# Narrow cross attention: the sixteen-key value products made once for all batches instead of beside each batch

**Profiler page.** How to read it: one execution, slowest core, us unless ns; L and a number is a source line. 1 busy time by engine, 2 the same in 40 slices (tenths; PEclk the granted TensorE clock), 3 DMA queues, 4 the chain that set the end, 5 groups by cost and what they waited for, 6 DMA issues and landing times. The chain is left out here.

```text
span 3012.0 us, 51340 instructions
## 1 busy us (share of the span) xinstructions
PE 2706.9 (90%) x19376; PEld 1702.7 (57%) x19376; DVE 1878.8 (62%) x2536; ACT 1399.5 (46%) x2672; POOL 1042.2 (35%) x884
## 2 busy tenths in 40 slices
PE   7999997999989998899989877679988899899898
PEld 5999963466556647433346523236643555554687
DVE  3666646322258827444468779868944999996433
ACT  3333344122157747322257654557767566662223
POOL 1222210133226514000036400016601999991562
PEclk9999999999999999999999988899999999999999
DMA  4000004211110000200000000000011121113224
GB/s 160 22 24 24 17 7 147 90 46 46 56 51 2 2 23 2 88 1 0 0 23 2 16 0 0 0 23 2 2 43 38 60 83 70 72 48 115 64 88 151
DMA packets 77017, 128.96 MB, mean 43 GB/s; under 512 B 12112, under 2 KB 54736, under 8 KB 76304
## 3 DMA queue, kind: packets, MB, share of 16 engines
q1 hardware_dynamic: 67888, 101.78, 9.9%
q0 software_dynamic: 8928, 24.39, 2.5%
HBM read 107.40 MB, written 18.74 MB: 42 GB/s over the span
## 5 line engine op out<-in xcount | busy, mean ns | idle before, releaser
L3498 POOL TENSOR_TENSOR h<-ssm_u,ss_bc 128x1024 f32<-128x1024 f32 x88 | 205.8, 2360 | 0.0
L3461 ACT ACTIVATE ssm_p_h<-ss_delta,ss_decay 128x256 f32<-128x256 f32 x352 | 146.6, 464 | 123.9 <-DVE ctxT L3535 81.7
L3408 PE MATMUL ssm_p_y<-ctxT,ident 128*128 128x512 f32 x412 | 187.7, 595 | 0.0
L684 POOL TENSOR_TENSOR xw_prob<-xw_prob,xw_rsum 128x512 f32<-128x512 f32 x64 | 65.3, 1041 | 259.2 <-DVE xw_rsum L633 259.2
L3530 DVE TENSOR_TENSOR_SCAN ssm_p_h<-ssm_p_h,h 128x1024 f32<-128x1024 f32 x64 | 145.8, 2279 | 8.8 <-ACT ssm_p_h L3461 6.8
L3488 POOL TENSOR_TENSOR ctxT<-ctxT,ss_bc 128x1024 f32<-128x1024 f32 x50 | 117.5, 2358 | 19.6 <-DVE ctxT L3528 19.6
L3408 PEld LDWEIGHTS ssm_p_y<-ctxT,ident 128*128 128x128 f32 x412 | 76.5, 192 | 79.2 <-issue 78.5
L515 PE MATMUL xw_p_q<-h,xw_m_h 128*128 (+1 forms) x1024 | 118.6, 277 | 1.3 <-PEq L60 1.3
L3392 PE MATMUL ssm_p_h<-ssm_b_diagonal,ssm_uT 128*128 128x128 f32 x640 | 82.1, 283 | 41.7 <-DVE ctxT L3535 21.2
L515 PEld LDWEIGHTS xw_p_q<-h,xw_m_h 128*128 128x128 f32 x1024 | 115.5, 192 | 6.9 <-issue 6.9
L523 PE MATMUL xw_p_q<-xw_u,xw_vo_h 128*128 128x128 f32 x1024 | 117.1, 275 | 1.2 <-ACT xw_u L587 1.2
(11 more groups left out here) (878 smaller groups left out, 7235.1 us busy)
## 6 DMA issues: line engine op xcount, KB each, us to landing
ss_bc<-ss_bc_rows SPq DMA_DIRECT2D x24, 896.0 KB, 4.2
xw_ctx_rows<-in_ctx_rows SPq DMA_DIRECT2D x32, 256.0 KB, 2.6
ss_bc<-ss_bc_rows SPq DMA_DIRECT2D x8, 768.0 KB, 3.9
L3f_rows<-L3f_rows_out SPq DMA_DIRECT2D x16, 384.0 KB, 3.9
L0f_wg<-in_L_ffn_gate SPq DMA_DIRECT2D x9, 512.0 KB, 9.5
L0f_wu<-in_L_ffn_up SPq DMA_DIRECT2D x9, 512.0 KB, 9.4
L0f_wd<-in_L_ffn_down SPq DMA_DIRECT2D x9, 512.0 KB, 9.5
L0f_rows<-L0f_rows_out SPq DMA_DIRECT2D x16, 256.0 KB, 4.3
```

Source lines behind the costliest of these rows:

```text
L684: g.tensor_tensor(prob[:, n % 2, part, :], prob[:, n % 2, part, :], bcast(rsum[:, 1, part], 2, S2), ALU.mult).then_inc(sem["normed"], 1)
L3408: mm = pe.matmul(p_y[:, 2 * half:2 * half + 2, :].rearrange("p e t -> p (e t)"), k.ident[:, :], weighed[n % RING_W][:, ts(half, CH)], star ...
L3461: i = act.activation(out[:, ts(e, CT)], delta[:, e, ts(c, CT)], ACT.Exp, scale=decay[:, E4 * s + e:E4 * s + e + 1])
L3498: g.tensor_tensor(tiles(drive[n % RING]), u[:, c % 2, :, :], bcast(bcs[:, row_b(s), :], 1, E4), ALU.mult).then_inc(sem["driven_g"], 1)
```

**Starting point.**

| what | before |
|---|---|
| median of three executions | 3019.54 us |
| profiled execution, its own time / span | 3013.81 us / 3012.0 us |
| TensorE busy over the span | 2706.9 us (90%) |
| VectorE / ScalarE / GpSimd busy | 62% / 46% / 35% |
| L1 loop, 895 to 1010 us: TensorE busy | 112.92 of 115 us |
| the same stretch: VectorE / ScalarE / GpSimd | 97.73 / 87.69 / 72.07 us |
| transfers of 256 KB, issue to landing (median) | 2.6 us |

**Reference program.**

```python
y_dca = y[:, -DCA:, :]          # 16 rows
y_main = y[:, :-DCA, :]         # 112 rows
kv_dca = (y_dca @ Wkv_dca + bkv_dca).reshape(b, DCA, 2, H, HD)
k_dca = _ln(kv_dca[:, :, 0], kn_dca_w, kn_dca_b)
v_dca = kv_dca[:, :, 1]
q = _ln((x @ Wq + bq).reshape(b, s1, H, HD), qn_w, qn_b)
kv = jnp.concatenate([y_main @ Wk + bk, y_main @ Wv + bv], axis=-1)
...
ctx = _attn(qT, k.transpose(0, 2, 1, 3), v.transpose(0, 2, 1, 3))
...
ctx_dca = _attn(qT, k_dca.transpose(0, 2, 1, 3), v_dca.transpose(0, 2, 1, 3))
...
ctx = ctx + DCA_WEIGHT * ctx_dca
return ctx @ Wo + bo
```

**Modification.** The 16 dca context rows of all batches are gathered by GpSimd into one buffer (512 rows). Ahead of the loop TensorE multiplies them with the dca value weights in four products of 128 rows and 256 columns, which replace one filling product of 512 columns; ScalarE copies them to SBUF in two copies. As each product holds eight batches on different partitions, 32 transfers bring each batch's 16 rows to partitions 0 to 15. In the loop the value product has 256 columns, and ScalarE's second copy reads the transferred rows in SBUF. The scores of the first batch wait for the two copies, since the four products use the score banks.

```diff
--- before.py
+++ after.py
@@ -1388,13 +1388,15 @@
     with ExitStack() as ctx:
         k.prefix = f"{layer}x_"
         sem = semaphores(nc, ctx, k.prefix, "merged_keys merged merged_bias merged_out copied projected biased squared tallied logged inverse widened scaled ready out_bias "
-                                            "zeroed valued v_main v_copied q_spread scored maxed shifted exped summed recip normed "
+                                            "zeroed dca_gathered dca_made dca_copied valued v_main v_copied q_spread scored maxed shifted exped summed recip normed "
                                             "turned turned_read mixed mixed_read out_proj added biased_x" + PackedNorm.SEMS)
         s_w = nc.alloc_semaphore(k.prefix + "weights_loaded")
         s_o = nc.alloc_semaphore(k.prefix + "out_weights_loaded")
         s_c = nc.alloc_semaphore(k.prefix + "pick_loaded")
         s_h = nc.alloc_semaphore(k.prefix + "heads_loaded")
         s_k = nc.alloc_semaphore(k.prefix + "key_weights_loaded")
+        GROUP = P // DCA
+        s_d = [nc.alloc_semaphore(f"{k.prefix}dca_values_moved{g}") for g in range(B // GROUP)]
         pick = sb(k, ctx, "pick", [P, P])
         of_head = sb(k, ctx, "tally", [P, 2, 32])
         heads = sb(k, ctx, "heads", [P, 2, 4, P])
@@ -1418,7 +1420,10 @@
         prob = sb(k, ctx, "prob", [P, 4, 4, H2, S2])
         probT = sb(k, ctx, "probT", [P, H2, 4, 2, S])
         us = sb(k, ctx, "u", [P, 2, H2, P])
+        dca_made = sb(k, ctx, "dca_made", [P, B // GROUP, D])
+        dca_values = sb(k, ctx, "dca_values", [DCA, 2 * GROUP, D])
         nmax = sb(k, ctx, "nmax", [P, 2, 2, 4, H2])
+        dca_keys = us[:, :, :, :].rearrange("p u o t -> p (u o t)")
         rsum = sb(k, ctx, "rsum", [P, 2, 4, 2, 4, H2])
         shifts = [k.vec(L + n) for n in ("qn_b", "kn_b", "kn_dca_b")]
         p_sf = ps(k, ctx, "p_s", [P, 4, CH])
@@ -1483,6 +1488,13 @@
             sp.dma_start(own_rows[:, :], k.dram["own_rows"]).then_inc(s_h, 16)
             sp.dma_start(wo[:, :, :], k.dram[L + "Wo"].rearrange("(a p) f -> p a f", p=P)).then_inc(s_o, 16)
             sp.dma_start(wv[:, :, :], k.dram[L + "Wv"].rearrange("n p f -> p n f")).then_inc(s_o, 16)
+            for n in range(B):
+                g, j = n // GROUP, n % GROUP
+                if j == 0:
+                    sp.wait_ge(sem["dca_copied"], g // 2 + 1)
+                    if g >= 2:
+                        sp.wait_ge(sem["v_copied"], GROUP * (g - 1))
+                sp.dma_start(dca_values[:, n % (2 * GROUP), :], dca_made[DCA * j:DCA * j + DCA, g, :]).then_inc(s_d[g], 16)
 
         @block.tensor
         def _(pe):
@@ -1571,11 +1583,21 @@
                     pe.wait_ge(sem["shifted"], n)
                 else:
                     pe.wait_ge(sem["scaled"], EARLY)
+                    pe.wait_ge(sem["dca_copied"], B // GROUP // 2)
                 for o in range(H2):
                     for r in range(4):
                         mm = pe.matmul(p_s[:, r, o, :], qx[32 * r:32 * r + 32, n % 4, o, :, :].rearrange("p j t -> p (j t)"),
                                        kk[32 * r:32 * r + 32, o, ts(n, S2)], start=True, stop=True, skip_group_check=True)
                 mm.then_inc(sem["scored"], 1)
+
+            def values_of_dca():
+                pe.wait_ge(s_o, 32)
+                pe.wait_ge(sem["dca_gathered"], 1)
+                pe.wait_ge(sem["scaled"], 2)
+                for g in range(B // GROUP):
+                    mm = pe.matmul(p_sf[:, g // 2, ts(g % 2, D)], dca_keys[:, ts(g, P)], wv[:, 1, :], start=True, stop=True, skip_group_check=True)
+                    if g % 2 == 1:
+                        mm.then_inc(sem["dca_made"], 1)
 
             def values(n):
                 if n >= 1:
@@ -1584,7 +1606,7 @@
                     pe.wait_ge(ln.sem["rstd"], 1)
                     pe.wait_ge(s_o, 32)
                 pe.wait_ge(sem["logged"], tallied_before(n + 2))
-                pe.matmul(p_v[:, :], k.ctxT[:, ts(n, S2)], wv[:, :, :].rearrange("p n f -> p (n f)"), start=True, stop=True, skip_group_check=True).then_inc(sem["valued"], 1)
+                pe.matmul(p_v[:, 0:D], k.ctxT[:, ts(n, S2)], wv[:, 0, :], start=True, stop=True, skip_group_check=True).then_inc(sem["valued"], 1)
 
             def turn(n, units):
                 pe.wait_ge(sem["normed"], n + 1)
@@ -1672,7 +1694,7 @@
             pe.wait_ge(ln.sem["normed"], NCH)
             keep_warm(pe, k, p_tw[:, 0, :], 1)
             widen(2)
-            keep_warm(pe, k, p_tw[:, 0, :], 1)
+            values_of_dca()
             for n in range(-1, B + 3):
                 step(n)
 
@@ -1740,7 +1762,9 @@
                         act.wait_ge(sem["mixed"], m - 1)
                     act.copy(own(m, slice(0, P)), p_v[:, 0:D].rearrange("p (g j d) -> p g j d", j=2, d=HD)).then_inc(sem["v_main"], 1)
                     act.wait_ge(sem["v_main"], m + 1)
-                    act.copy(own(m, slice(0, DCA)), p_v[0:DCA, D:2 * D].rearrange("p (g j d) -> p g j d", j=2, d=HD)).then_inc(sem["v_copied"], 1)
+                    if m % GROUP == 0:
+                        act.wait_ge(s_d[m // GROUP], 16 * GROUP)
+                    act.copy(own(m, slice(0, DCA)), dca_values[:, m % (2 * GROUP), :].rearrange("p (g j d) -> p g j d", j=2, d=HD)).then_inc(sem["v_copied"], 1)
                 if within(n, 3, B + 3):
                     m = n - 3
                     act.wait_ge(sem["mixed"], m + 1)
@@ -1784,6 +1808,9 @@
             biased_squares(2)
             add_bias(2)
             inverse(2)
+            for n in range(B // GROUP // 2):
+                act.wait_ge(sem["dca_made"], n + 1)
+                act.copy(dca_made[:, 2 * n:2 * n + 2, :].rearrange("p g f -> p (g f)"), p_sf[:, n, :]).then_inc(sem["dca_copied"], 1)
             act.wait_ge(sem["zeroed"], 1)
             for n in range(-1, B + 3):
                 step(n)
@@ -1858,6 +1885,7 @@
 
         @block.gpsimd
         def _(g):
+            g.tensor_copy(dca_keys.rearrange("p (b s) -> p b s", s=DCA), k.ctxT[:, :].rearrange("p (b s) -> p b s", s=S2)[:, :, 0:DCA]).then_inc(sem["dca_gathered"], 1)
             g.memset(vx[:, :, :, :, :], 0.0).then_inc(sem["zeroed"], 1)
 
             def affine(i):
```

**Estimate beforehand.** TensorE was taken as the loop's tightest engine, setting 18 of 32 steps, with VectorE setting the others. Three layers of 7.7 us saved less 1.2 us in the head gave 19.5 us off 3019.5, so 3000 us, range 2986 to 3015.

**After the run.** New time over old: 0.9957, so close to no change.

The kernel after the change takes 3003.76 us (median of six executions, 3001.29 to 3006.32), against 3017.89 us before (median of six); the ratio is 0.9957, 95% interval [0.9947, 0.9967], which is 13.0 us less (10 to 16); the two medians lie 14.1 us apart. The profiled execution took 3006.32 us over a span of 3004.5 us, 7.5 us less than the profiled execution before (3012.0).

A forecast was written before the change was run, and what follows sets the result against it.

The forecast's parts named there:

- the direction and the mechanism: L1 to L3 loops: the kernel gets faster (chance 0.72) because the value product in TensorE's queue has half the columns.
- the price of a column: Value product in the loop: half the columns save about 0.43 us a batch where TensorE sets the step.
- the end of the head: Before each layer's first scores: four products (about 1.7 us) and a second copy (about 0.6 us) delay them 1.2 us.
- the transfers: Ahead of the first copied values: small, with about 18 us to land, so they should be hidden.
- TensorE's granted clock: Slower case: waiting TensorE loses clock, about 6 us a layer; saving confined to 2 us a layer, 3035 us; slower 0.10.
- the saving of the loop: Loop of each layer: 18 of 32 steps, project and tally, save 0.43 us each, 7.7 us a layer.
- the step that was read as TensorE's: One L1 loop step: maxima subtracted at 961.76, next scores only at 963.34, so TensorE's queue set it and the saving counts.

**Why the prediction was right.**

Right: the direction and the mechanism. The time, 3003.76 us measured (3017.89 before, ratio 0.9957 [0.9947, 0.9967]), lies in the range of 2986 to 3015 us and near the 3000 us forecast, but the saving was put too high: 19.5 us forecast (from 3019.54, the median of three executions), 13.0 us measured (10 to 16). The main cause of what was saved is the shorter value product in TensorE's queue: with the half width alone, no other part of the change and the dca values left out, the kernel took 2997.07 us (3016.86 before, measured with it; ratio 0.9944, 16.9 us less), and with the whole change but the 512 columns put back it took 3020.69 us (ratio 1.0010, 3.0 us more than before).

Right: the price of a column. Half the columns were to save 0.43 us a batch. The project steps of L1, in which TensorE had no idle time, fell by 0.41 to 0.51 us each.

Right: the end of the head (the part of a layer ahead of its loop) was to move by 1.2 us, as the four products and two copies stand ahead of the first scores. The head went from 29.47 to 30.74 us in each layer, 1.27 us more and 3.8 us in three. Right too: the transfers (16 KB, 1.8 us from issue to landing in the median) are hidden, for with them left in and the 512 columns put back the loop from batch 5 on (from VectorE's first maximum of batch 5 to that of batch 31) took 130.8 us a layer, as before, and 125.5 us with the whole change. Nor did TensorE's granted clock fall from the shorter queue: from batch 5 on it was 1.00 in all three layers, before and after.

A step of the loop holds the scores of one batch, the value product, mixing and turning of earlier ones, and often one part of a projection unit, by which it is named here: project (four products of 512 columns), tally (sums of squares, into the bank of the value product) or widen; even steps also hold the output projection.

Mis-sized: the saving of the loop, put at 18 steps a layer (the project and tally steps) at 0.43 us, 7.7 us. The loop of L1 gained 5.3 us up to its last scores, nearly all of it in 11 of the 28 steps with a value product that lie there. The term failed in three places. Of the 18 steps, three lie ahead of the first value product and had nothing to save, 1.3 us. The eight tally steps that are left were taken as TensorE's and were not: they gave 0.1 us and not 3.4. The four even widen steps were taken as VectorE's and were not: they gave 1.9 us and not nothing. The last one partly cancels the others, so that the time came out as near as it did is in part luck.

Windows of the kernel before, one step each (project, even tally, odd widen, odd tally, even widen) and then three light ones; the columns are the stretch in us, its length, the busy time of TensorE, its weight loads, VectorE, ScalarE and GpSimd, the granted clock, and the DMA's share and GB/s:

```profile
953.88:959.15 5.27, 5.27 (x67) 3.39 (x68) 4.02 (x8) 3.96 (x11) 5.27 (x6) 1.00 0.02 5
959.15:964.13 4.98, 4.98 (x84) 3.52 (x86) 4.44 (x9) 4.92 (x12) 2.46 (x4) 1.00 0.02 3
964.13:969.14 5.01, 4.94 (x76) 3.40 (x77) 4.97 (x9) 2.80 (x7) 1.80 (x3) 1.00 0.00 0
944.11:948.12 4.01, 3.83 (x74) 2.42 (x74) 3.94 (x8) 3.27 (x9) 1.49 (x3) 1.00 0.01 4
1010.80:1016.56 5.76, 5.44 (x83) 4.26 (x84) 5.35 (x10) 4.08 (x9) 2.89 (x4) 1.00 0.01 3
1020.56:1032.97 12.41, 11.82 (x192) 8.46 (x190) 12.20 (x24) 9.00 (x19) 7.69 (x10) 1.00 0.01 3
```

The same steps of the kernel after:

```profile
957.08:961.84 4.76, 4.76 (x67) 3.31 (x67) 4.00 (x8) 3.59 (x9) 4.76 (x6) 1.00 0.03 5
961.84:966.81 4.97, 4.78 (x84) 3.57 (x86) 4.44 (x9) 4.91 (x12) 3.11 (x4) 1.00 0.01 3
966.81:971.81 5.00, 4.54 (x76) 3.39 (x77) 4.97 (x8) 3.18 (x7) 1.81 (x3) 1.00 0.00 0
947.87:951.87 4.00, 3.58 (x76) 2.58 (x77) 3.93 (x8) 3.89 (x10) 1.91 (x3) 1.00 0.02 4
1011.82:1017.03 5.21, 5.03 (x83) 4.20 (x84) 5.18 (x10) 3.71 (x7) 2.73 (x4) 1.00 0.01 3
1021.02:1033.42 12.40, 10.87 (x191) 8.55 (x190) 12.19 (x24) 9.37 (x19) 7.85 (x10) 1.00 0.01 3
```

- Project: TensorE is busy 5.27 of 5.27 us, and the step falls by 0.51 us. GpSimd's row is as full, 5.27 us before and 4.76 of 4.76 after, and did not hold the step.
- Even tally: this is the step that was read as TensorE's, because the scores began at 963.34, long after VectorE had subtracted the maxima at 961.76; TensorE is busy 4.98 of 4.98 us. But its queue holds the tally, which the program lets go only after ScalarE's second copy, and ScalarE is busy 4.92 of the same 4.98 us. After the change TensorE stands still 0.19 us ahead of the tally, until that copy ends, and the step stays at 4.97 us. With the tally let go after ScalarE's first copy, the even tally steps of L1 fell by 0.27 us each, TensorE was busy 4.71 of 4.71 us again, and the kernel took 2999.08 us.
- Odd tally and odd widen, and the light steps: VectorE is busy 3.94 of 4.01, 4.97 of 5.01 and 12.20 of 12.41 us before. They keep their length, and TensorE only gets emptier (12.41 us with 11.82 busy, then 12.40 with 10.87). That VectorE sets them is argued from these rows; no run made its work shorter.
- Even widen: VectorE is busy 5.35 of 5.76 us before, so there was room; 5.18 of 5.21 after, which leaves it hardly any. One of the four was 5.48 us before and also ended at 5.21, so it gave only 0.27 us.

So the loops gave 5.3 us a layer, and the value products after the last scores 0.4 us more, which was not forecast; less the head's 1.3 us that is 13.2 us in three layers, where 3 x (7.7 - 1.2) = 19.5 us was forecast.

**What to carry to other kernels.**

In a pipeline over in-order engines, count a saving step by step, and ask in each step which wait ends last once the work is shorter. First check that the step holds the work at all: three of the 18 steps counted here did not. Busy time alone does not answer it. In one kind of step TensorE was busy 4.98 of 4.98 us and 0.43 us less work for it gave next to nothing (0.01 us in two of the three), as its next product stood behind a copy of ScalarE; in another GpSimd's row was as full as TensorE's, 5.27 of 5.27 us, and the step fell by 0.51 us all the same. When a consumer no longer reads a buffer, the waits that guarded that buffer should be moved to the last reader that is left: here that took 0.27 us off each of three steps a layer.

**What the runs showed of the hardware.**

ScalarE's copy of 16 x 256 float32 values took 362 ns from PSUM and 404 ns from SBUF: the copy that no longer reads the product's bank is 42 ns longer. The Trainium skill, "Perfetto Trace Analysis", section "Optimizing Scalar/DVE Operations", gives ScalarE an overhead for each instruction of about 93 ns on SBUF and about 51 ns on PSUM; that difference is 42 ns too, as in this case's two rows. The page gives these as busy times of the engine and says that profiled latency shows about twice as much; the rows here differ by the single difference, and no run here shows either overhead by itself.

A transfer of 16 KB from SBUF to SBUF took 1.8 us from issue to landing in the median, and SyncE issued 16 in 10.81 us, 0.68 us each. Each batch needs one such transfer, and a step of the loop with a value product takes 3.99 us or more, so the queue is far from full.
